# Waits carried by the instructions behind them, and a bf16 rounding constant, in a fused decoder layer on eight cores

## The chip, the cores and the metric

The kernel runs on the 8 cores of one Trainium2 chip. The batch of 128 sequences is split so that each core computes 16 of them. The cores exchange nothing. The metric is the device time of the slowest core, in microseconds (us).

## What is computed

A decoder layer with the norm behind each part: self attention with a relative time bias, cross attention, and a gated feed-forward network whose operands are rounded to FP4 in blocks of 16. Cut to what matters:

```python
x = layernorm(x + self_attention(x))              # x is (128, 128, 256), 16 heads of 16
x = layernorm(x + cross_attention(x, ctx))        # ctx is (128, 128, 256)
h = silu(fp4_linear(x, w_gate)) * fp4_linear(x, w_up)      # 704 wide
x = layernorm(x + fp4_linear(h, w_down))

def fp4_quant_dequant(x):
    scale = maximum(max(abs(xb)) / 6, 1e-12)      # xb: blocks of 16
    q = GRID[searchsorted(MID, abs(xb / scale))] * sign(xb) * scale   # GRID 0 .5 1 1.5 2 3 4 6
```

## The kernel before

The program is written by hand, engine by engine, in the five functions under `block.sync`, `block.tensor`, `block.scalar`, `block.gpsimd` and `block.vector`. Each engine works through its own list in order. There is no scheduler: the order of the calls is the order of the queue. Engines meet through named semaphores (`SEMS`). A producer ends its instruction with `then_inc`, and a consumer calls `wait_ge` ahead of its own. In the kernel before, each `wait_ge` is an instruction of its own in the consumer's queue. `at_least` (L187) is a `wait_ge` that is left out for a count of zero. It protects buffers that are used again, and so it is mostly fulfilled long before it is reached.

The work has three stretches.

**Stage one** (loop over `i` in 17 passes, one sequence of self attention each). PE projects queries and keys, multiplies them once for the row maxima, transposes the maxima, multiplies again in three split parts and applies the exponentials to the values. DVE takes the maxima in two halves (`maxima`, L951), computes the low parts of queries and keys (L927, L932) and of values (L1029), inverts the denominators (L957) and normalises the context (L963). For `i` below 12 DVE also rounds one piece of 384 columns of the feed-forward weights to FP4 (`scale_blocks`, L908 to L913; `rounding_constants`, L917 and L918; the addition at L1022), and POOL finishes the piece (L818, L819).

**Between the stages** the 16 tiles of the second attention's keys and values are projected (`keys_values`, in the groups of `MEM_TILES`). PE projects a tile, ACT copies its high part and prepares a later tile, DVE computes its low part.

**Stage two** (loop over `r` in 20 steps) is a pipeline of five parts over five different sequences: first norm (`o`), scores (`sc`), context (`cx`), gate and up (`ga`), down (`dn`). In one step DVE adds the residual of the cross attention (`r_n`, L1041), takes its statistics (L1045), the maxima of the next scores (L951, twice), normalises (L1053) and then rounds the normalised row to FP4. The class `Rounding` issues that as `maxima` L1062, `nudge` L1067, `reciprocal` L1072, `scales` L1075, `divide` L1080, `exponents` L1084, `constants` L1089, `add` L1093, then a subtraction (L1214) and the scaling (L1219). The same ten steps for the two halves of the hidden row `h` (352 columns each) are interleaved with them. ACT then copies the high part (L723), POOL subtracts it (L879), PE transposes both parts (L357), projects the first norm's context (L292), and computes gate and up (L298) and the cross attention's output (L292), which the next step's `r_n` reads.

Nearly every DVE instruction of the rounding reads what an earlier one wrote. `mark` raises the semaphore `dve_step` and `ready` waits for it, so that each such pair has a `wait_ge` between them:

```python
def mark(ins):
    links[0] += 1
    ins.then_inc(s["dve_step"], 1)
    return links[0]

def ready(count):
    dve.wait_ge(s["dve_step"], count)
```

The FP4 rounding itself adds and takes off a constant of 1.5 * 2^22 times the value's power of two. `exponents` masks the exponent bits of the divided value as uint32, and `constants` takes the maximum with 1 and multiplies. The buffers of the constant are `wmagic` (weights), `xm_c` (x) and `hm` (h), all fp32.

Of the kernel before, what the change touches and what calls it, by code (L numbers as in the profile page):

```python
# [5 lines left out]
ALU = mybir.AluOpType  # L6
# [4 lines left out]
BF16 = mybir.dt.bfloat16  # L11
U32 = mybir.dt.uint32

CORES = 8
P = 128
D = 256
# [10 lines left out]
HALF = I // 2  # L27
# [8 lines left out]
PARTS = ((0, 0), (0, 1), (1, 0))  # L36
EXPONENT = 0x7F800000
ROUND_HALF = 1.5 * 2.0 ** 22
# [7 lines left out]
PIECE = 3 * P  # L46
# [27 lines left out]


def build(nc, xt, x, ctxt, w_self, w_cross, w_ffn, small, out):

    ctx_dram = nc.dram_tensor("ctx_dram", (H, TILES * P * HD), F32, kind="Internal").ap()
    es = ExitStack()
    with es:  # L80
        def sb(name, shape, dt=F32):
            return es.enter_context(nc.sbuf_tensor(name, shape, dt))
# [15 lines left out]
        wnorm = sb("wnorm", [P, PIECES, PIECE])  # L98
        wmagic = sb("wmagic", [P, 2, PIECE])
        wblock = sb("wblock", [P, PIECES, 3, PIECE // BLK])  # L100
# [61 lines left out]
        xn_c = sb("xn_c", [P, D])  # L162
        xm_c = sb("xm_c", [P, D])
        xs_c = sb("xs_c", [P, 3, D // BLK])
# [5 lines left out]
        hh = sb("hh", [P, 2, HALF])  # L170
        hm = sb("hm", [P, 2, HALF])
        hs = sb("hs", [P, 2, 3, HALF // BLK])
# [8 lines left out]
        def blocks(ap):  # L181
            return ap.rearrange("p (n e) -> p n e", e=BLK)

        def spread(ap):
# [87 lines left out]
        @block.tensor  # L272
        def _(pe):
            def heads_project(to, w, src, first, n, biased, continued=False):
# [301 lines left out]
        @block.scalar  # L576
        def _(act):
            def copy_queries(side, src, part=0):
# [207 lines left out]
        @block.gpsimd  # L786
        def _(pool):
            links = [0]
# [100 lines left out]
        @block.vector  # L889
        def _(dve):  # L890
            links = [0]
# [10 lines left out]
            def link(ins):  # L902

                ready(mark(ins))
# [10 lines left out]
            def rounding_constants(norm, magic):  # L915

                link(dve.tensor_scalar(magic.bitcast(U32), norm.bitcast(U32), EXPONENT, None, ALU.bitwise_and))  # L917
                return mark(dve.tensor_scalar(magic, magic, 1.0, ROUND_HALF, ALU.max, ALU.mult))  # L918
# [136 lines left out]
            class Rounding:  # L1055
# [26 lines left out]
                def exponents(self):  # L1082
                    ready(self.done)
                    self.done = mark(dve.tensor_scalar(self.magic.bitcast(U32), self.norm.bitcast(U32), EXPONENT, None,  # L1084
                                                       ALU.bitwise_and))
# [254 lines left out]
```

## Time and profile before

| | |
|---|---|
| median of 3 runs | 505.67 us (505.32 to 507.29) |
| span of the profiled execution, slowest core (core 6) | 504.1 us |
| own time of the profiled execution | not listed apart from its span |
| span of the other cores | 496.3 to 504.0 us |
| instructions on one core | 17347 |
| busy: PE / DVE / ACT / POOL | 81% / 77% / 62% / 38% of the span |

The span runs from the first to the last instruction of a core. The median is 1.6 us longer than it. "Busy" counts compute instructions only, and waits are not counted. In the chain of waits a piece named `DVEq`, `ACTq` or `POOLq` is an instruction of that engine's sequencer, here a wait that stands alone, and "issue" is time in which nothing shown held the engine.

### The profile page before, as it was taken

The page shows a single profiled execution, that of the slowest core. Times are in us where ns is not written, and L with a number is a line of the kernel's source. Part 1 is how long each engine was busy: PE and PEld are TensorE (multiplying, and loading weights), DVE is VectorE, ACT ScalarE, POOL GpSimd, SP SyncE. Part 2 cuts the span into 40 slices and gives each one's busy share as a digit, 9 for nine tenths or more (in the row PEclk, how much of TensorE's full clock was granted, in tenths as well). Part 3 has the DMA queues.
Part 4 walks back from the last instruction along what each step waited for, and adds up shares of the span by engine and source line. Part 5 has one row for each costly group of instructions (what it writes and reads, how often), then busy time and mean ns, then how long its engine had stood idle before and what let it go on. Part 6 is the DMA issues. An engine that isn't in the chain of part 4 may idle for free.

```text
span 504.1 us, 17347 instructions; the slowest of 8 cores (496.3 to 504.1 us)
## 1 busy us (share of the span) xinstructions
PE 406.3 (81%) x5892; PEld 294.3 (58%) x5892; DVE 387.8 (77%) x988; ACT 312.0 (62%) x595; POOL 191.0 (38%) x319
## 2 busy tenths in 40 slices
PE   2699898988888867869878978887887898786863
PEld 1467575756567755646656755665665565564532
DVE  3788989898732334488998898999889899888880
ACT  2378787878847573555766666576666666654232
POOL 1032313131102431116545644654563564455411
PEclk9999999999979998799999899999989999999997
DMA  7922121212622100011011011101101100000000
GB/s 205 306 102 23 14 23 15 23 14 24 133 63 29 44 22 22 2 23 23 3 33 34 12 24 33 34 2 34 34 1 33 34 13 2 12 13 12 2 11 21
DMA packets 42325, 19.00 MB, mean 38 GB/s; under 512 B 34048, under 2 KB 40192, under 8 KB 42112
## 3 DMA queue, kind: packets, MB, share of 16 engines
q1 hardware_dynamic: 42240, 17.90, 15.4%
q8 instruction: 49, 0.80, 0.7%
q14 instruction: 36, 0.29, 0.2%
HBM read 13.70 MB, written 4.19 MB: 35 GB/s over the span
## 4 chain that ended last, share of the span: by engine, by line
PE 39%; DVE 28%; issue 18%; ACT 7%; POOL 3%; DMA 2%; DVEq 1%; ACTq 0%; POOLq 0%; SPq 0%
PE scores L298 10%; DVE mx L951 8%; PE work L292 5%; PE work L282 4%; PE work L351 3%; PE work L345 3%; PE work L357 2%; PE scores L311 2%; PE work L475 2%; DMA xt_a<-xt 2%; PE scores L357 2%; PE work L298 2%; DVE q L927 1%; POOL xq L879 1%; DVE wnorm L913 1%
## 5 line engine op out<-in xcount | busy, mean ns | idle before, releaser
L951 DVE TENSOR_REDUCE mx<-scores 128x8 bf16<-128x1024 f32 x64 | 76.1, 1214 | 0.9 <-PE scores L311 0.9
L298 PE MATMUL scores<-wgu,xqt 128*128 128x352 f16 x384 | 62.3, 312 | 1.8 <-ACT xqt L736 1.8
L590 ACT ACTIVATE e<-scores 128x1024 f32<-128x1024 f32 x64 | 62.3, 1034 | 1.8 <-PE scores L328 1.6
L298 PEld LDWEIGHTS scores<-wgu,xqt 128*128 128x128 f16 x384 | 37.4, 98 | 20.9 <-issue 2.4
L580 ACT ACTIVATE q<-work,qk_scale 128x256 f16<-128x256 f32 x96 | 40.2, 474 | 13.7 <-PE work L527 10.4
L345 PE MATMUL work<-e,v 128*32 128x128 f32 x1024 | 41.8, 298 | 5.5 <-issue 3.0
L475 PE MATMUL work<-wdn,hqt 128*128 128x256 f16 x288 | 37.8, 280 | 9.4 <-ACT hqt L763 9.4
L615 ACT ACTIVATE scores<-bias_kq 128x1024 f32<-128x1024 f32 x32 | 32.8, 1024 | 17.3 <-DVE mx L951 17.2
L818 POOL TENSOR_TENSOR wnorm<-wnorm,wmagic 128x384 f32<-128x384 f32 x12 | 11.9, 996 | 72.7 <-DVE wnorm L1022 72.7
L763 ACT ACTIVATE hqt<-work 128x768 f16<-128x768 f16 x32 | 24.2, 807 | 22.3 <-PE work L357 22.3
L475 PEld LDWEIGHTS work<-wdn,hqt 128*128 128x128 f16 x288 | 26.7, 100 | 16.5 <-issue 11.7
L597 ACT ACTIVATE mt<-work 128x512 bf16<-128x512 bf16 x32 | 19.0, 593 | 26.9 <-PE work L335 26.9
L345 PEld LDWEIGHTS work<-e,v 128*32 128x32 f32 x1024 | 27.9, 116 | 12.9 <-issue 11.1
L282 PE MATMUL work<-xt_a,wself 128*128 128x128 f16 x384 | 32.6, 237 | 0.0
L873 POOL TENSOR_TENSOR x<-x,x 128x256 f16<-128x256 f32 x16 | 11.6, 722 | 48.7 <-ACT x L777 48.7
L879 POOL TENSOR_TENSOR xq<-xq 128x256 f16<-128x256 f32 x16 | 10.8, 672 | 48.0 <-ACT xq L723 48.0
L850 POOL TENSOR_TENSOR hq<-tg,hs 128x352 f32<-128x352 f32 x30 | 26.3, 877 | 6.0 <-POOL tg L848 5.5
L848 POOL TENSOR_TENSOR tg<-tg,hm 128x352 f32<-128x352 f32 x30 | 28.0, 934 | 1.4 <-DVE tg L1093 1.4
L1106 DVE SCALAR_TENSOR_TENSOR hh<-th,scores 128x352 f32<-128x352 f32 x32 | 16.5, 516 | 15.3 <-ACT th L693 15.3
L282 PEld LDWEIGHTS work<-xt_a,wself 128*128 128x128 f16 x384 | 27.7, 107 | 0.0
L857 POOL TENSOR_TENSOR hq<-hq 128x352 f16<-128x352 f32 x30 | 25.6, 854 | 3.9 <-ACT hq L699 3.1
L357 PE MATMUL scores<-ident,x 128*128 128x128 f16 x64 | 6.5, 228 | 23.3 <-ACT e L590 18.3
(164 smaller groups left out, 1064.2 us busy)
## 6 DMA issues: line engine op xcount, KB each, us to landing
wraw<-w_ffn SPq DMA_DIRECT2D x3, 768.0 KB, 16.4
xt_a<-xt SPq DMA_DIRECT2D x4, 512.0 KB, 15.6
x_o<-x SPq DMA_DIRECT2D x16, 128.0 KB, 2.6
ctx_dram<-ctx SPq DMA_DIRECT2D x16, 128.0 KB, 4.3
wraw<-ctxt SPq DMA_DIRECT2D x4, 512.0 KB, 9.1
att<-ctx_dram SPq DMA_DIRECT2D x16, 128.0 KB, 3.0
out<-y_sb SPq DMA_DIRECT2D x16, 128.0 KB, 1.7
wself<-w_self SPq DMA_DIRECT2D x2, 512.0 KB, 8.8
```

Of the source, the lines that this page charges most:

```text
L282: ins = pe.matmul(to[:, cols], w[:, w_part, c // KC, kc, (c % KC) * P:(c % KC + 1) * P], src[:, x_part, kc, :], start=(not biased and kc = ...
L298: ins = pe.matmul(to[:, 0:width], lhs[:, x_part, c, :], w(w_part, c), start=(c == 0 and n == 0), stop=(c == KC - 1 and n == len(PARTS) - 1))
L345: ins = pe.matmul(to[c0:c0 + ROWS, (h // 4) * P:(h // 4 + 1) * P], a.v[:, side, h, :], a.e[:, g, idx, :], start=True, stop=True)
L357: ins = pe.transpose(to16[:, (first + c) * P:(first + c + 1) * P], src[:, part, c * P:(c + 1) * P], ident16[:, :])
L475: ins = pe.matmul(bank[0][:, 0:D], hqt16[:, h_part, c * P:(c + 1) * P], wdn[:, w_part, c, :], start=(n == 0 and c == 0), stop=(n == len(PA ...
L580: ins = act.activation(flat(a.q[:, side, part, m, :, :]), src[:, 0:KC * P], ACT.Copy, scale=qk_scale[:, m:m + 1])
L590: act.activation(t.e[:, 2 * pair:2 * pair + 2, :, :].rearrange("p g h n -> p (g h n)"), scores[:, 2 * pair:2 * pair + 2, :].rearrange("p g ...
L615: return act.activation(scores[:, 2 * pair:2 * pair + 2, :].rearrange("p g (h n) -> p (g h) n", n=P), table[:, :].unsqueeze(1).broadcast_t ...
L848: link(pool.tensor_tensor(tg[:, half, :], tg[:, half, :], hm[:, half, :], ALU.subtract))
L850: pool.tensor_tensor(blocks(hq[:, half, :]), blocks(tg[:, half, :]), spread(hs[:, half, 0, :]), ALU.mult).then_inc(s["hf" + str(half)], 1)
L857: pool.tensor_tensor(hq16[:, 1, to], hq[:, half, :], hq16[:, 0, to], ALU.subtract)\
L951: dve.tensor_reduce(at[:, 2 * pair:2 * pair + 2, :, 0], scores[:, 2 * pair:2 * pair + 2, :].rearrange("p g (h k) -> p g h k", k=P), AX_X, ...
```

## The change

A small class `Carried` is laid over the engine objects of PE, ACT, POOL and DVE. Its `wait_ge` only remembers the wait. If one is already remembered, that older one is issued as an instruction of its own. The next compute instruction takes the remembered wait with it (`_wait_ge`). So of a group of waits ahead of an instruction the last rides on the instruction, and those ahead of it stay instructions of their own. SP's list is as before. The order of the compute instructions on every engine, and what each waits for, stay the same.

In the built program the waits that are instructions of their own go from 972 to 433 on PE, from 915 to 417 on ACT, from 1165 to 246 on DVE, and from 425 to 119 on POOL. As many ride on compute instructions instead.

The second part: the rounding constant is stored as bf16. Its mask is applied to the upper 16 bits of each fp32 value, read with a step of two, and the constant step then works in place on bf16. The addition and subtraction that use it take one fp32 and one bf16 operand.

```diff
+class Carried:
+    def __init__(self, engine):
+        self.engine, self.wait = engine, None
+    def wait_ge(self, sem, count):
+        if self.wait:
+            self.engine.wait_ge(*self.wait)
+        self.wait = sem, count
+    def carry(self, ins):
+        if self.wait:
+            ins._wait_ge(*self.wait)
+            self.wait = None
+        return ins
+    def matmul(self, *a, **k):
+        return self.carry(self.engine.matmul(*a, **k))
...
-EXPONENT = 0x7F800000
+EXPONENT = 0x7F80
...
-        wmagic = sb("wmagic", [P, 2, PIECE])
+        wmagic = sb("wmagic", [P, 2, PIECE], BF16)
-        xm_c = sb("xm_c", [P, D])
+        xm_c = sb("xm_c", [P, D], BF16)
-        hm = sb("hm", [P, 2, HALF])
+        hm = sb("hm", [P, 2, HALF], BF16)
...
+        def upper(ap):
+            return ap.bitcast(U16).rearrange("p (n two) -> p n two", two=2)[:, :, 1]
...
         @block.tensor
-        def _(pe):
+        def _(engine):
+            pe = Carried(engine)
...
-                link(dve.tensor_scalar(magic.bitcast(U32), norm.bitcast(U32), EXPONENT, None, ALU.bitwise_and))
+                link(dve.tensor_scalar(magic.bitcast(U16), upper(norm), EXPONENT, None, ALU.bitwise_and))
```

`block.scalar`, `block.gpsimd` and `block.vector` get the same two lines as `block.tensor`, and `exponents` of the class `Rounding` the same edit as `rounding_constants`.

## Rows read from the trace of the kernel before

**Rows 1.** The page: busy time of the engines; the chain that ended last.
```profile
PE 406.3 (81%) x5892; PEld 294.3 (58%) x5892; DVE 387.8 (77%) x988; ACT 312.0 (62%) x595; POOL 191.0 (38%) x319
...
PE 39%; DVE 28%; issue 18%; ACT 7%; POOL 3%; DMA 2%; DVEq 1%; ACTq 0%; POOLq 0%; SPq 0%
```

**Rows 2.** Busy time in stage one's DVE-bound part and in stage two.
```profile
20.00:112.00 92.00, 79.97 (x1582) 58.27 (x1580) 81.71 (x184) 71.28 (x118) 26.29 (x32) 1.00 0.23 50
...
200.00:460.00 260.00, 214.31 (x2852) 153.98 (x2853) 227.93 (x622) 164.90 (x325) 127.44 (x214) 0.97 0.08 19
```

**Rows 3.** Chain of waits, stage one, one pass: start us, us, what.
```profile
107.11 0.03 issue
107.13 0.02 DVEq L900
107.15 0.05 issue
107.20 0.19 DVE wblock L909
```

**Rows 4.** Timeline of DVE, stage one: start us, us, operation [idle before <-releaser].
```profile
103.89 2.35 DVE L951 TENSOR_REDUCE mx<-scores 128x8 bf16<-128x1024 f32 x2
...
108.62 0.36 DVE L917 TENSOR_SCALAR wmagic<-wnorm 128x384 uint32<-128x384 uint32 x1 [0.17 <-DVE wnorm L913]
...
111.89 0.42 DVE L963 TENSOR_TENSOR ctx<-work,rden 128x256 f32<-128x256 f32 x1 [0.17 <-DVE rden L957]
112.23 1.22 DVE L951 TENSOR_REDUCE mx<-scores 128x8 bf16<-128x1024 f32 x1
```

**Rows 5.** Chain of waits, stage two, from one step's x rounding to PE.
```profile
298.68 0.68 POOL xq L879
...
315.51 0.02 ACTq L721
315.53 0.04 issue
315.57 0.02 ACTq L191
315.59 0.04 issue
315.63 0.42 ACT xq L723
...
316.10 0.08 issue
...
316.19 0.68 POOL xq L879
316.87 0.25 issue
```

**Rows 6.** Chain of waits between the stages.
```profile
163.73 0.14 issue
163.86 0.81 PE work L298 x6
...
167.19 0.82 PE work L298 x6
...
175.18 0.25 issue
```

**Rows 7.** Groups of instructions by line: busy us, mean ns of one.
```profile
L1022 DVE TENSOR_TENSOR wnorm<-wnorm,wmagic 128x384 f32<-128x384 f32 x12 | 6.7, 557 | 1.1
L1053 DVE TENSOR_SCALAR x<-r_n,mv_n,rstd_n 128x256 f32<-128x256 f32 x16 | 6.6, 412 | 1.5 <-POOL rstd_n L827 1.1
L1084 DVE TENSOR_SCALAR xm_c<-xn_c 128x256 uint32<-128x256 uint32 x16 | 4.7, 293 | 0.4
L917 DVE TENSOR_SCALAR wmagic<-wnorm 128x384 uint32<-128x384 uint32 x12 | 4.3, 360 | 2.0 <-DVE wnorm L913 1.7
```

**Rows 8.** Timeline, stage two: the division of h's two halves, a POOL subtraction.
```profile
312.90 0.69 POOL L873 TENSOR_TENSOR x<-x,x 128x256 f16<-128x256 f32 x1 [3.13 <-ACT x L777]
312.97 0.99 DVE L1080 TENSOR_TENSOR tg<-hh,hs 128x352 f32<-128x352 f32 x1
...
317.79 0.48 DVE L1080 TENSOR_TENSOR tg<-hh,hs 128x352 f32<-128x352 f32 x1
```

**Rows 9.** PE: twelve small transposes in the chain; the mean of one.
```profile
306.83 0.83 PE work L357 x12
...
L357 PE MATMUL work<-ident,hq 128*128 128x128 f16 x192 | 13.3, 218 | 5.2 <-POOL hq L857 2.3 <-DVE mv_f L1049 1.5
```

More of the change, by code:

```diff
@@ L11 @@
 BF16 = mybir.dt.bfloat16
-U32 = mybir.dt.uint32
+U16 = mybir.dt.uint16
 CORES = 8
@@ L73, with transpose, activation, memset @@
 ).split()
+class Carried:
[12 more added lines that the diff above has]
+        return self.carry(self.engine.matmul(*a, **k))
+    def transpose(self, *a, **k):
+        return self.carry(self.engine.transpose(*a, **k))
+    def activation(self, *a, **k):
+        return self.carry(self.engine.activation(*a, **k))
+    def memset(self, *a, **k):
+        return self.carry(self.engine.memset(*a, **k))
+    def tensor_copy(self, *a, **k):
+        return self.carry(self.engine.tensor_copy(*a, **k))
+    def tensor_scalar(self, *a, **k):
+        return self.carry(self.engine.tensor_scalar(*a, **k))
+    def tensor_tensor(self, *a, **k):
+        return self.carry(self.engine.tensor_tensor(*a, **k))
+    def scalar_tensor_tensor(self, *a, **k):
+        return self.carry(self.engine.scalar_tensor_tensor(*a, **k))
+    def tensor_reduce(self, *a, **k):
+        return self.carry(self.engine.tensor_reduce(*a, **k))
+    def reciprocal(self, *a, **k):
+        return self.carry(self.engine.reciprocal(*a, **k))
+    def bn_stats(self, *a, **k):
+        return self.carry(self.engine.bn_stats(*a, **k))
+    def bn_aggr(self, *a, **k):
+        return self.carry(self.engine.bn_aggr(*a, **k))
 def build(nc, xt, x, ctxt, w_self, w_cross, w_ffn, small, out):
@@ L576, in _ @@
         @block.scalar
-        def _(act):
+        def _(engine):
+            act = Carried(engine)
             def copy_queries(side, src, part=0):
@@ L786, in _ @@
         @block.gpsimd
-        def _(pool):
+        def _(engine):
+            pool = Carried(engine)
             links = [0]
@@ L889, in _ @@
         @block.vector
-        def _(dve):
+        def _(engine):
+            dve = Carried(engine)
             links = [0]
@@ L1083, in exponents @@
                     ready(self.done)
-                    self.done = mark(dve.tensor_scalar(self.magic.bitcast(U32), self.norm.bitcast(U32), EXPONENT, None,
+                    self.done = mark(dve.tensor_scalar(self.magic.bitcast(U16), upper(self.norm), EXPONENT, None,
                                                        ALU.bitwise_and))
```

## The prediction
> **What bounds the kernel now.** I read the page first. No engine is full, and the chain that ended last is PE 39%, DVE 28% and "issue" 18% [rows 1]. So about a fifth of the span is time between instructions, and the change aims at a part of it. The busy time by stretch comes next: DVE is busy 81.7 of 92 us in stage one up to 112 us and 227.9 of 260 us in stage two, and PE 80.0 and 214.3 [rows 2]. Then I read the chain in order of time, to see what a dependent pair pays.
>
> In stage one the chain stays on DVE. Where an instruction reads what the last one wrote, the chain shows 0.03 us of issue (the semaphore arrives), 0.02 us of a wait instruction, 0.05 us of issue, and only then the next operation [rows 3]: some 0.10 us, in which DVE does nothing. With two waits in front it is 0.17 us [rows 4], so a second wait costs 0.07 us although it is long fulfilled. One pass lasts 112.23 - 103.89 = 8.34 us [rows 4].
>
> In stage two the period is 316.19 - 298.68 = 17.51 us [rows 5]. The loop is one serial path through four engines: PE's cross attention output, DVE from `r_n` to the scaled `xq`, ACT's copy, POOL's subtraction, PE's transposes, the first norm's projection, gate and up, and round again. ACT's entry has two waits and costs 0.02 + 0.02 + 0.04 + 0.02 + 0.04 = 0.14 us, POOL's ends with 0.08 us of issue behind its wait, and PE starts 0.25 us after POOL's end [rows 5]. Between the stages PE starts 0.14 us after its releaser where the late wait is the last of its group, and 0.25 us where a fulfilled one follows [rows 6]. So one more wait costs PE 0.11 us.
>
> **What a carried wait is worth.** For a single late wait on DVE, the 0.03 us of semaphore travel stays. From below the gain is the wait instruction itself, 0.02 us. From above it is that and the 0.05 us behind it, 0.07 us [rows 3]. I take 0.05 us. The reason is in the ACT rows: one wait instruction follows the other after 0.04 us, and the copy follows the last one after the same 0.04 us [rows 5]. So this time looks like fetching and decoding any instruction, which can be done ahead if the wait is held with the instruction. Where a late wait is followed by a fulfilled one, the late one still stands alone and one whole slot goes: 0.07 us on DVE, 0.06 on ACT, 0.11 on PE. POOL's single wait goes from 0.13 us to some 0.05, and I take 0.08.
>
> The Trainium skill has two descriptions that would differ here. Perfetto Trace Analysis, section DVE / Act Engine Instruction, has an instruction pushed into a wait queue while the sequencer goes on decoding. By that rule the whole 0.07 us can go. Vector Engine (DVE) Microarchitecture Reference, section 1.2, has the semaphore wait issued before the opcode is read. By that rule only the instruction's own time goes, and the total would be that of the first rival below. The trace has no carried wait, so it shows neither.
>
> **The bf16 constant.** `constants` has one source, and in fp32 its form takes 293 ns for 256 columns and 360 for 384 [rows 7], so (360 - 293) / 128 = 0.52 ns a column. No 16-bit copy from SBUF stands in DVE's rows, so the gain lies between nothing and all of the 0.52 ns a column. I take half of it, 0.26 ns: 0.10 us for 384 columns, 0.09 for 352, 0.07 for 256. `exponents` keeps its count of columns, and I take its time as unchanged. If the step of two cost it the fast form, it would run as the plain forms do, 557 ns for 384 and 412 for 256 [rows 7]: 0.20 and 0.12 us more. The additions are one column per cycle before and after: nothing. The subtractions on POOL are hidden behind its idle time.
>
> By the Trainium skill, VectorE: DVE Perf Modes, section The perf-mode tier table, a scalar operation runs four elements per cycle in bf16 against two in fp32. An estimate from its figures for 2048 elements, (1227 - 693) / 2048, is 0.26 ns too. The sum would be the same by it.
>
> **The sum.**
> - Stage one, 11 passes (92 / 8.34). On DVE's path are five single waits (before L909, L910, L913, L918, L1022), 0.25 us; two double ones (before L917 and L963), 0.14 us; and `constants`, 0.10 us. Together 0.49 us a pass, 5.4 us. ACT is busy 71.3 and PE 80.0 of the 92 us [rows 2], so both can follow to 7.85 us a pass.
> - The last four passes round no weights. Three waits late on DVE or ACT a pass, 0.3 us: 0.9 us together over three periods.
> - Between the stages a tile takes 167.19 - 163.86 = 3.33 us [rows 6]. ACT saves a slot of 0.06, DVE 0.05 and PE 0.07 of its 0.14. That is 0.18 us for ten tiles that are waited for: 1.8 us.
> - Stage two, a step: `r_n` has two waits, 0.07. Five single links (into L1045, into L1062, once through the interleaved L1067 and L1072, into L1084 and L1089) at 0.05 make 0.25. `constants` counts for x (0.07) and for h's first half, which DVE does in between (0.09): 0.16. ACT saves 0.06, POOL 0.08, and PE 0.11 at the transposes. Together 0.73 us. With 260 / 17.51 = 15 steps this is 10.9 us. PE's own stretch is dense and gives nothing.
> - The tail of 44 us has the same links with less beside them: 44 / 17.51 x 0.73 = 1.8 us. The start has some 6 links, 0.3 us.
>
> 5.4 + 0.9 + 1.8 + 10.9 + 1.8 + 0.3 = 21.1 us of the profiled 504.1 us gives 483.0. The median stands 1.6 us above that span, and I carry this over: **484.6 us**.
>
> No wait is added, no instruction moved. What becomes late next in stage two is PE: its transposes of `xq` would then follow the query projection with less room.
>
> **The rivals.**
> 1. *The carried wait holds the sequencer*, and the instruction is only decoded once it is fulfilled. Then each of the seven links of a stage one pass gives 0.02 us, with the constant 0.24 us x 11 = 2.6; a step of stage two gives 8 x 0.02 + 0.05 (PE) + 0.16 = 0.37, x 15 = 5.6; the rest 2. That is 10 us: 495.5. For it: the trace has no carried wait. Against it: ACT's equal 0.04 us. Chance 0.26.
> 2. *A collision ends.* The division of h's first half takes 0.99 us and that of the second 0.48. It starts 0.07 us after a POOL subtraction of 0.69 us did [rows 8], and seems held by it. Both get earlier, DVE by 4 x 0.05 + 0.07 = 0.27 us, POOL by 0.11 (PE) + 2 x 0.06 (ACT) + 0.06 = 0.29. If DVE gets in first, a step loses 0.51 us more, 7.7 us in 15: 477. Chance 0.12. The rows place both shifts so close that the present order is likelier.
> 3. *PE drains at each carried wait* (slower). Now a wait instruction is done while earlier matmuls stream. If a matmul that carries one, and the weight load with it, were checked only when the array is empty, each would expose what streaming hides: a transpose takes 218 ns from start to end, and twelve in a row 0.83 / 12 = 0.07 us each [rows 9], so 0.15 us, and up to 0.25 with the load. PE's stretch of a step has some seven such groups: 1.75 x 15 = 26 us there, and some 5 us elsewhere, where PE has slack. 484.6 + 31 = 515. It decides the sign from 21.1 / 105 = 0.20 us for each carried wait. For it: nothing in the rows. Chance 0.05.
> 4. *The masks lose their fast form*: 0.20 x 11 in stage one and (0.12 + 0.18) x 15 in stage two, 6.7 us back: 491. Chance 0.10.
>
> **How the numbers follow.** The forecast's own case has 0.44, within 480 to 489. The rest, 0.03, is that the loops beside this path hold the period and almost nothing comes out. The range reaches from the collision's end, 476, to the first rival with part of the masks' loss, 497, and leaves out the third rival, that last case and the outer ends of the first two. A measurement of this kernel can tell about 0.5%, 2.5 us, from no change. Faster has the forecast, rivals 1, 2 and 4 but for a combination of the two bad ones: 0.91. Same: 0.04. Slower: 0.05.
>
> **What would show it.** In the chain after, a dependent DVE pair should show no `DVEq` piece, and a gap of 0.05 us where it was 0.10; if it shows 0.08, rival 1 holds. A pass of stage one should last 7.85 us, and a step of stage two 16.8. `constants` should take 0.26 us for 384 columns and `exponents` 0.36 as now. The entry of PE behind POOL should fall from 0.25 to 0.14 us, and PE's groups should follow each other as closely as now. The division of h's first half tells rival 2: 0.99 us or 0.48. The prediction is wrong if the gaps stay at 0.10 us, if they shrink and the two periods do not, or if PE's busy time grows in stage two.

## The result, and the profile after

The changed kernel takes **469.27 us** (median of 4 runs, 468.84 to 470.17) against 505.5 us in the same job. The ratio is 0.9285, with a 95% interval of 0.9263 to 0.9306. It is faster, as forecast, but by 36 us where the forecast said 21. It also lies below the range, whose lower end was 476. Some executions of any kernel here are slower, with the cores of a die at a lower granted clock, and the times and ratios in this document leave them out.

The page of the changed kernel, slowest core 3 with a span of 468.3 us (its profiled execution took 470.17 us): busy time, and the chain that ended last.

```profile
PE 396.7 (85%) x5892; PEld 286.3 (61%) x5892; DVE 375.5 (80%) x988; ACT 311.4 (66%) x595; POOL 188.6 (40%) x319
...
PE 44%; DVE 21%; ACT 14%; issue 12%; DMA 4%; POOL 2%; SPq 0%; ACTq 0%; DVEq 0%; POOLq 0%
```

Against [rows 1], "issue" has gone from 18% to 12%, and DVE from 28% to 21% of a chain that is itself shorter. PE leads the chain now with 44%, ACT's share has doubled to 14%. The same two stretches as in [rows 2] by busy time (first PE, PE weight load, DVE, ACT, POOL; then granted clock, DMA share, GB/s):

```profile
20.00:112.00 92.00, 85.22 (x1709) 61.89 (x1709) 86.53 (x195) 76.11 (x127) 26.30 (x33) 0.96 0.24 47
200.00:460.00 260.00, 225.60 (x2892) 158.83 (x2890) 234.19 (x674) 168.10 (x330) 137.46 (x232) 0.99 0.07 20
```

DVE fits 195 instructions into the 92 us where it had 184, and 674 into the 260 us where it had 622. In the calls of the changed kernel every line is the line of `Carried` that issues it: L94 matmul, L97 transpose, L100 activation, L109 tensor_scalar, L112 tensor_tensor, L115 scalar_tensor_tensor, L118 reduce, L121 reciprocal, L124 and L127 the statistics, L84 a wait that stands alone. So I go by the names of the tiles. The timeline of DVE in one pass of stage one:

```profile
98.56 2.35 DVE L118 TENSOR_REDUCE mx<-scores 128x8 bf16<-128x1024 f32 x2
...
101.22 0.54 DVE L118 TENSOR_REDUCE wblock<-wraw 128x24 f32<-128x384 f32 x1
101.79 0.18 DVE L109 TENSOR_SCALAR wblock<-wblock 128x24 f32<-128x24 f32 x1
102.01 0.30 DVE L121 RECIPROCAL wblock<-wblock 128x24 f32<-128x24 f32 x1
...
102.34 0.56 DVE L112 TENSOR_TENSOR wnorm<-wraw,wblock 128x384 f32<-128x384 f32 x1
103.01 0.36 DVE L109 TENSOR_SCALAR wmagic<-wnorm 128x384 uint16<-128x384 uint16 x1
103.40 0.26 DVE L109 TENSOR_SCALAR wmagic<-wmagic 128x384 bf16<-128x384 bf16 x1
...
106.31 1.22 DVE L118 TENSOR_REDUCE mx<-scores 128x8 bf16<-128x1024 f32 x1
```

A dependent pair now stands 101.79 - 101.22 - 0.54 = 0.03 us apart, where [rows 3] had 0.10. The double wait ahead of the exponents costs 103.01 - 102.34 - 0.56 = 0.11 us, and was 0.17 [rows 4]. The exponents take 0.36 us as before [rows 7], although they now read 16-bit words with a step of two, and the constant 0.26 us, where this form took 0.36 in fp32. The pass lasts 106.31 - 98.56 = 7.75 us, and was 8.34.

In stage two, the same view of DVE over one step:

```profile
286.30 0.42 DVE L112 TENSOR_TENSOR r_n<-work,x 128x256 f32<-128x256 f32 x1 [0.31 <-PE work L94]
...
292.10 0.52 DVE L112 TENSOR_TENSOR tg<-hh,hs 128x352 f32<-128x352 f32 x1
292.53 0.89 DVE L112 TENSOR_TENSOR xn_c<-xn_c,xm_c 128x256 f32<-128x256 f32 x1
...
302.85 0.43 DVE L112 TENSOR_TENSOR r_n<-work,x 128x256 f32<-128x256 f32 x1 [0.30 <-PE work L94]
```

The step is 302.85 - 286.30 = 16.55 us, and was 17.51 [rows 5]. The division of h's first half (`tg<-hh,hs`) fell from 0.99 us [rows 8] to 0.52, but the addition behind it (`xn_c<-xn_c,xm_c`) took 0.89. The groups of instructions by line tell what that is worth (busy us, mean ns of one), first before, then after:

```profile
L1080 DVE TENSOR_TENSOR tg<-hh,hs 128x352 f32<-128x352 f32 x32 | 21.3, 666 | 0.0
...
L1093 DVE TENSOR_TENSOR xn_c<-xn_c,xm_c 128x256 f32<-128x256 f32 x16 | 7.4, 461 | 0.1
...
L1214 DVE TENSOR_TENSOR xn_c<-xn_c,xm_c 128x256 f32<-128x256 f32 x16 | 6.6, 415 | 0.1
```

```profile
L112 DVE TENSOR_TENSOR xn_c<-xn_c,xm_c 128x256 f32<-128x256 f32 x32 | 19.5, 609 | 0.1
L112 DVE TENSOR_TENSOR tg<-hh,hs 128x352 f32<-128x352 f32 x32 | 16.1, 504 | 0.0
```

A step has two of each. That is 2 x (666 - 504) = 324 ns gained and 2 x 609 - (461 + 415) = 342 ns lost. The collision with POOL's subtraction moved one operation on, and nothing came of it. POOL's subtraction itself takes 0.83 us on average in stage two now, and took 0.73.

The chain of waits of the same step shows what ends last now:

```profile
288.40 1.13 DVE mx L118
289.53 0.27 issue
289.80 0.40 PE work L97 x4
...
290.28 0.07 ACT mt L100
...
291.76 0.34 ACT x L100
...
292.15 1.03 ACT e L100
293.18 0.11 issue
293.29 0.38 PE scores L97 x4
...
302.78 0.02 DVEq L84
302.80 0.04 issue
302.85 0.44 DVE r_n L112
```

It no longer runs through the rounding of x and POOL [rows 5]. From the maxima it goes to PE's transposes, to ACT's exponentials, and then PE is dense from 293.29 to 302.75 us.

**Where the 35.8 us of span went.** I cut the spans of the two slowest cores (core 6 before, core 3 after) at the starts of the maxima.

| stretch | before | after | gain | forecast |
|---|---|---|---|---|
| start, to the first maxima | 21.0 | 20.7 | 0.3 | 0.3 |
| stage one, 12 passes | 100.1 | 93.9 | 6.2 | 5.4 |
| the next two passes | 15.4 | 15.0 | 0.4 | 0.9 with the next |
| the pass while the context is loaded | 12.9 | 9.0 | 3.9 | |
| between the stages | 32.6 | 30.7 | 1.9 | 1.8 |
| stage two, up to the last maxima | 267.3 | 249.8 | 17.5 | 10.9 |
| tail | 54.9 | 49.2 | 5.7 | 1.8 |

So three places hold the miss: stage two, the tail, and one pass. The prediction let its tail begin at 460 us, and this table at the last maxima, some 11 us earlier. The median stands 1.0 us above the span, where I had carried over 1.6. Both figures mix executions: the profiled one took 470.17 us itself, 1.8 above its span.

### The profile page after: what moved, and what is told of

Read it like the earlier page. It is cut to its first block, busy times and chain, and to the rows that moved or that the text cites. A ratio compares the mean times of both kernels' runs of the same rounds, so it can differ in the third digit from the quotient of the medians.

```text
span 468.3 us, 15085 instructions; the slowest of 8 cores (464.5 to 468.3 us)
## 1 busy us (share of the span) xinstructions
PE 396.7 (85%) x5892; PEld 286.3 (61%) x5892; DVE 375.5 (80%) x988; ACT 311.4 (66%) x595; POOL 188.6 (40%) x319
## 2 busy tenths in 40 slices
DMA packets 42309, 18.85 MB, mean 40 GB/s; under 512 B 34048, under 2 KB 40192, under 8 KB 42112
## 4 chain that ended last, share of the span: by engine, by line
PE 44%; DVE 21%; ACT 14%; issue 12%; DMA 4%; POOL 2%; SPq 0%; ACTq 0%; DVEq 0%; POOLq 0%
PE work L94 22%; PE scores L94 15%; DVE mx L118 8%; PE work L97 5%; ACT x L100 3%; ACT scores L100 3%; DMA wself<-w_self 3%; PE scores L97 2%; DVE q L115 2%; DMA wraw<-ctxt 2%; ACT e L100 2%; POOL x L112 2%; DVE r_n L112 1%; ACT v L100 1%; ACT ct L100 1%
## 5 line engine op out<-in xcount | busy, mean ns | idle before, releaser
L118 DVE TENSOR_REDUCE mx<-scores 128x8 bf16<-128x1024 f32 x64 | 76.1, 1214 | 0.4 <-PE scores L94 0.3
L94 PE MATMUL scores<-wgu,xqt 128*128 128x352 f16 x384 | 63.4, 316 | 1.1 <-ACT xqt L100 1.1
L100 ACT ACTIVATE e<-scores 128x1024 f32<-128x1024 f32 x64 | 62.3, 1035 | 2.4 <-PE scores L94 2.4
L94 PEld LDWEIGHTS scores<-wgu,xqt 128*128 128x128 f16 x384 | 37.7, 99 | 21.0 <-ACT xqt L100 1.8
L100 ACT ACTIVATE q<-work,qk_scale 128x256 f16<-128x256 f32 x96 | 40.2, 473 | 12.2 <-PE work L94 12.2
L100 ACT ACTIVATE scores<-bias_kq 128x1024 f32<-128x1024 f32 x32 | 32.8, 1024 | 16.1 <-DVE mx L118 16.0
L94 PE MATMUL work<-wdn,hqt 128*128 128x256 f16 x288 | 36.5, 274 | 7.0 <-ACT hqt L100 7.0
L94 PE MATMUL work<-e,v 128*32 128x128 f32 x1024 | 40.4, 290 | 1.5 <-ACT e L100 1.4
L100 ACT ACTIVATE hqt<-work 128x768 f16<-128x768 f16 x32 | 24.2, 808 | 20.8 <-PE work L97 20.8
L112 POOL TENSOR_TENSOR wnorm<-wnorm,wmagic 128x384 f32<-128x384 f32 x12 | 11.0, 914 | 65.9 <-DVE wnorm L112 65.9
L100 ACT ACTIVATE mt<-work 128x512 bf16<-128x512 bf16 x32 | 19.0, 592 | 24.3 <-PE work L97 24.3
L94 PEld LDWEIGHTS work<-wdn,hqt 128*128 128x128 f16 x288 | 25.8, 98 | 13.7 <-ACT hqt L100 9.8
L94 PEld LDWEIGHTS work<-e,v 128*32 128x32 f32 x1024 | 26.7, 114 | 8.8 <-issue 3.6
L112 POOL TENSOR_TENSOR x<-x,x 128x256 f16<-128x256 f32 x16 | 12.8, 800 | 47.2 <-ACT x L100 47.2
L94 PE MATMUL work<-xt_a,wself 128*128 128x128 f16 x384 | 31.2, 231 | 0.0
L115 DVE SCALAR_TENSOR_TENSOR hh<-th,scores 128x352 f32<-128x352 f32 x32 | 16.5, 516 | 15.5 <-ACT th L100 15.5
L112 POOL TENSOR_TENSOR hq<-tg,hs 128x352 f32<-128x352 f32 x30 | 27.2, 907 | 4.2
L112 POOL TENSOR_TENSOR hq<-hq 128x352 f16<-128x352 f32 x30 | 25.9, 865 | 5.7 <-ACT hq L100 5.7
L94 PEld LDWEIGHTS work<-xt_a,wself 128*128 128x128 f16 x384 | 26.5, 104 | 0.0
L112 POOL TENSOR_TENSOR xq<-xq 128x256 f16<-128x256 f32 x16 | 10.7, 671 | 38.9 <-ACT xq L100 38.9
L112 POOL TENSOR_TENSOR tg<-tg,hm 128x352 f32<-128x352 f32 x30 | 25.6, 854 | 1.1 <-DVE tg L112 1.1
L97 PE MATMUL scores<-ident,x 128*128 128x128 f16 x64 | 6.7, 230 | 21.2 <-POOL x L112 10.9
```

The costliest lines, as they stand in the source:

```text
L94: return self.carry(self.engine.matmul(*a, **k))
L97: return self.carry(self.engine.transpose(*a, **k))
L100: return self.carry(self.engine.activation(*a, **k))
L112: return self.carry(self.engine.tensor_tensor(*a, **k))
L115: return self.carry(self.engine.scalar_tensor_tensor(*a, **k))
L118: return self.carry(self.engine.tensor_reduce(*a, **k))
```

## The experiments

Times are medians, ratios those to the kernel before of the same job with their 95% interval. A pass and a step are the time between the starts of the maxima in the steady part, taken from each trace: 8.35 and 17.53 us before, 7.75 and 16.55 us after.

### The change in its parts

`e1_carry_only` is the changed kernel with the fp32 constant. `e2_bf16_only` is the kernel before with the bf16 constant alone.

```diff
-        xm_c = sb("xm_c", [P, D], BF16)
+        xm_c = sb("xm_c", [P, D])
...
-                link(dve.tensor_scalar(magic.bitcast(U16), upper(norm), EXPONENT, None, ALU.bitwise_and))
+                link(dve.tensor_scalar(magic.bitcast(U32), norm.bitcast(U32), EXPONENT, None, ALU.bitwise_and))
```

> The constant stays fp32, the waits ride on all four engines. Theory A (links: what is gained is the slot of each late wait on the path, and DVE's links are worth 0.08 us each, not 0.05): the bf16 constant is worth 0.10 us a pass x 11 and 0.16 us a step x 15, 3.5 us, so about 473 us; a stage one pass 7.85 us, a step of stage two 16.6 to 16.7. Theory B (PE: most of the gain beyond the forecast comes from PE's queue running ahead of its waits): the same total within 1 us of 470, since DVE's constants are then covered.

> The waits stay instructions of their own, the constant is bf16. Theory A: a pass 8.25 us instead of 8.35, a step 17.37 instead of 17.53, 502 us. Theory B: DVE's step is covered by PE's waits, 505 us.

Three kernels let only some engines carry their waits, all with the fp32 constant: DVE, PE, and later ACT and POOL together. For the other engines the two lines of the change are taken back:

```diff
-        def _(engine):
-            pe = Carried(engine)
+        def _(pe):
```

> Only DVE's instructions carry waits, the constant stays fp32. Theory A: a pass 7.85 us (five single links at 0.08, two double ones at 0.07, from 8.35), a step 17.06 (six links), so 505.5 - 5.5 - 7 - 3 = 490 us. Theory B: a pass 8.1 us or more and a total above 496, because PE's waits still hold the loop.

> Only PE's matmuls carry waits. Theory A: a pass stays 8.35 us (DVE's list sets it), a step loses the one slot behind POOL, 17.42, total 502 to 504. Theory B: total below 495, and the stop of PE in pass 14 (1.1 to 3.5 us before) is gone.

> Only ACT's and POOL's instructions carry waits, fp32 constant. Theory A: 0.06 us for ACT's and 0.08 for POOL's entry of a step, 17.39 us a step, a pass stays 8.35, pass 15 to 16 gets 0.6 us shorter; the stop in pass 14 stays; total 502. Rival (what is left of the gain, 2 to 3 us, is theirs): a step at 17.25 and less, total below 500.

| kernel | time | ratio | pass | step |
|---|---|---|---|---|
| DVE carries | 486.33 | 0.9631 [0.9605, 0.9657] | 7.86 | 16.95 |
| PE carries | 495.2 | 0.9806 [0.9787, 0.9825] | 8.35 | 17.42 |
| ACT and POOL carry | 497.89 | 0.9853 [0.9828, 0.9877] | 8.35 | 17.29 |
| all carry, fp32 | 474.15 | 0.9393 [0.9369, 0.9417] | 7.86 | 16.67 |
| bf16 alone | 503.93 | 0.998 [0.9966, 0.9994] | 8.25 | 17.46 |
| the change | 469.27 | 0.9285 [0.9263, 0.9306] | 7.75 | 16.55 |

Theory A has the pass right in all of these, and the steps within 0.11 us (16.95 where 17.06 was expected with DVE alone, 17.29 against 17.39 with ACT and POOL). It missed the totals by up to 7 us, most with PE alone (495.2 against 502 to 504). There theory B was right that PE's stop (taken up below) would go; its totals for DVE alone and for all four engines were wrong. With ACT and POOL alone the rival had the total right (below 500).

The pass belongs to DVE alone: 0.49 us by its waits, 0.10 by the constant. The step is shared: 0.58 DVE, 0.11 PE, 0.24 ACT and POOL, 0.07 to 0.12 the constant. In the step these nearly add up (0.93 for the carries one by one, 0.86 together). In the totals, 18.7 + 9.9 + 7.4 = 36.0 us one by one stand against 30.9 together. Cut by the same stretches, the slowest cores show where these 5 us are counted twice. In stage two DVE, PE, and ACT with POOL gain 9.2, 3.2 and 5.8 us one by one, 18.1 in sum, against 15.7 together. In the tail it is 2.8, 1.0 and 1.8, 5.6 in sum, against 3.1. Part of that are single longer steps, which come and go: bf16 alone has several steps of 18.85 us, and gains only 1.1 us where eleven passes of 0.10 and fifteen steps of 0.07 make 2.2.

### The links by themselves

`e7_links_alone` is the changed kernel, in which the waits of `ready` on `dve_step` are instructions of their own again. All other waits are as in the change, also the two of a pass's waits on `dve_step` that are written without `ready` (ahead of the division and of the exponents).

```diff
-                dve.wait_ge(s["dve_step"], count)
+                if dve.wait:
+                    dve.engine.wait_ge(*dve.wait)
+                    dve.wait = None
+                dve.engine.wait_ge(s["dve_step"], count)
```

> The changed kernel, with DVE's waits for its own instructions (dve_step) as instructions of their own again and all others carried. Theory A: DVE's own links carry most of DVE's share; a pass goes back to 8.2 us, a step to 17.0 or 17.1, total 484 to 488. Rival: what DVE gains comes from its waits for other engines; total below 474.

481.37 us, ratio 0.9535 [0.9503, 0.9568]. The pass is 8.03 to 8.13 us and the step 16.99 to 17.35. The rival, below 474 us, is refuted, and the total is still 3 us below what theory A expected. The timeline of DVE has the gap back:

```profile
103.84 0.54 DVE L118 TENSOR_REDUCE wblock<-wraw 128x24 f32<-128x384 f32 x1
104.48 0.18 DVE L109 TENSOR_SCALAR wblock<-wblock 128x24 f32<-128x24 f32 x1
```

104.48 - 103.84 - 0.54 = 0.10 us against 0.03. So a link is worth 0.07 us. The four links of a pass that stand alone again make 4 x 0.07 = 0.28 us, and the pass went from 7.75 to 8.03. In the total, the links of `ready` are worth 481.37 - 469.27 = 12.1 us.

### The pass in which PE stopped

Only PE's list was changed in `e3_carry_pe`, and one pass near 137 us of the span went from 11.46 (median of the cores) to 7.69 us, with no other pass changed. In the kernel before, the timeline of PE on core 6 has a hole there that no semaphore explains:

```profile
136.90 0.40 PE L311 MATMUL scores<-k,q 32*128 32x128 f16 x8
140.25 1.94 PE L345 MATMUL work<-e,v 128*32 128x128 f32 x32 [2.95 <-issue]
```

Busy time by stretch shows the DMA engines full in it (share 1.00, 323 GB/s):

```profile
137.20:140.30 3.10, 0.15 (x8) 0.16 (x8) 2.05 (x3) 1.52 (x3) 0.67 (x1) 0.86 1.00 323
```

The queues from 130 to 142 us: the four context loads of 512 KB, and two packets of the queue that brings instructions:

```profile
q1 hardware_dynamic: 4448, 2.34, 89.9%
q8 instruction: 2, 0.03, 1.5%
...
wraw<-ctxt SPq DMA_DIRECT2D x4, 512.0 KB, 9.1
```

The packets of that queue fit the holes. PE stops in this pass on seven of the eight cores of the kernel before, and resumes 1.0 to 1.5 us after a packet of 16 KB of queue 8 has landed (on core 6 it landed at 139.10 us, and PE resumes at 140.25). On core 5, which does not stop, the packet had landed at 133.63 us, and the next one began at 140.04.

My theory was that PE had come to the end of the instructions it holds while the next ones stood behind these loads. Three experiments test it. `e4_spread_before` issues the four loads one a pass in the kernel before, and `e5_spread_after` does it in the changed kernel:

```diff
-                    for n in range(TILES // XT_LOAD):
-                        tiles = slice(n * XT_LOAD, (n + 1) * XT_LOAD)
-                        sp.dma_start(mem_t[:, tiles, :], ctxt[:, tiles]).then_inc(s["mem_in" + str(n)], 16)
+                if i >= PIECES:
+                    n = i - PIECES
+                    tiles = slice(n * XT_LOAD, (n + 1) * XT_LOAD)
+                    sp.dma_start(mem_t[:, tiles, :], ctxt[:, tiles]).then_inc(s["mem_in" + str(n)], 16)
```

> The kernel before, with the four transfers of the context issued one a pass (passes 12 to 15) instead of all at once in pass 12. Theory C (DMA): PE's stop of 1.1 to 3.5 us in pass 14, in the middle of matmuls that wait for nothing, is its code that arrives late behind those transfers; pass 14 then takes 7.7 us on every core instead of 7.8 to 13.8, and the total falls by 4 to 6 us, to about 500.5. Theory D (place in the list): the stop belongs to the place in PE's list; it stays and the total is 505.

> The same edit on the changed kernel. Theory C: pass 14 takes 7.5 us on every core instead of 7.5 to 9.05, total 467.8. Theory D: no difference from 469.3.

`e12_pe_padded` keeps the carried waits of PE, and puts one more wait, fulfilled from the start, ahead of its groups, until PE's list has 971 waits of its own where the kernel before has 972:

```diff
     def wait_ge(self, sem, count):
         if self.wait:
             self.engine.wait_ge(*self.wait)
+        elif self.extra:
+            self.engine.wait_ge(*self.extra)
```

> PE alone carries its waits, and a fulfilled wait stands as an instruction of its own ahead of each group, so that PE's list has 971 such instructions, as the kernel before had 972. Theory F (length): PE's stop in pass 14 went away because the shorter list reaches another place when its code is fetched; with the old length it comes back, pass 14 at 9 to 13 us on most cores, total 500 to 503. Rival G (carrying itself): pass 14 stays at 7.7 us, and the total is 495 to 497.

| kernel | time | ratio | this pass, median and longest core |
|---|---|---|---|
| before | 505.5 | 1 | 11.46 / 13.78 |
| PE carries | 495.2 | 0.9806 [0.9787, 0.9825] | 7.69 / 8.38 |
| PE carries, list as long as before | 499.6 | 0.9886 [0.986, 0.9912] | 11.06 / 13.96 |
| before, loads spread | 500.09 | 0.9905 [0.9874, 0.9937] | 7.69 / 7.69 |
| after | 469.27 | 0.9285 [0.9263, 0.9306] | 8.32 / 9.05 |
| after, loads spread | 469.26 | 0.9295 [0.9266, 0.9324] | 7.49 / 7.50 |

The padded kernel has the hole back in the same place on five of its cores, with no other pass changed. The timeline of PE on its slowest core, 5:

```profile
140.20 1.93 PE L96 MATMUL work<-e,v 128*32 128x128 f32 x31 [3.32 <-issue]
```

There too PE resumes 1.3 to 1.5 us after such a packet. So the stop needs both: the transfers close together, and a certain place in PE's list. The change moves the second, by the 539 instructions that are gone from the list. The changed kernel keeps a smaller hole of 0.85 us on core 3, at 134.82 us. To take that away too made the pass even on all cores, as theory C expected, but gave no measured difference in the time, as theory D did (0.9295 against 0.9285, intervals overlap).

### The order of the waits in a group

`Carried` lets the last wait of a group ride. Often `at_least` stands last, for a buffer that has long been free, and the late wait stands alone ahead of it. `e6_late_last` issues the waits of `at_least` alone, ahead of the remembered one.

```diff
-            if count > 0:
+            if count > 0 and getattr(eng, "wait", None):
+                eng.engine.wait_ge(s[name], count)
+            elif count > 0:
```

> The changed kernel, with the buffer waits (at_least) issued alone ahead of the remembered wait, so that the wait that is late rides on the instruction and the fulfilled one stands alone. Theory A (slots): the two double links of a pass lose 0.07 us each, a pass 7.6 us; in a step the entries of ACT lose 0.06 us each and PE's maxima transposes 0.1 to 0.2, a step 16.2 us; total 461 to 463. Rival: the order of the waits of a group does not matter, 469.

> The changed kernel with both edits: buffer waits alone ahead of the late one, and the context's transfers one a pass. Theory A and C together: pass 14 takes 7.35 us on every core, a step 16.40; total 465 to 466. Rival: the stop in pass 14 is made up for by the slowest core's place elsewhere, 466.9 as without the second edit.

`e6_late_last`: 466.85 us, 0.9252 [0.9221, 0.9284], pass 7.61, step 16.40. The pass is as expected. The step (16.2) and the total (461 to 463) are not, and the interval just overlaps that of the changed kernel. `e11_late_last_spread`, which has the spread loads too: 465.59 us, 0.9221 [0.92, 0.9242], as expected. Against the changed kernel with spread loads (469.26 us) it differs by the order of the waits alone, and there the intervals lie apart. In the chain of `e6_late_last`, the transposes of the maxima follow DVE by 0.05 us, where the changed kernel had 0.27:

```profile
301.47 1.13 DVE mx L118
302.59 0.05 issue
302.64 0.40 PE work L97 x4
```

### Which loop sets the step

`e8_pool_x_short` is the kernel before, and `e9_pool_x_short_after` the changed one, with one of POOL's subtractions cut from 256 columns to one. It is the one for the first norm's row (L873), which lies beside the division of h's first half [rows 8]. The subtraction of `xq` (L879), which the chain of [rows 5] runs through, stays whole. The low part of the first norm's row is left out.

```diff
-                    pool.tensor_tensor(x1_16[:, 1, :], x1[:, o % 3, :], x1_16[:, 0, :], ALU.subtract)\
+                    pool.tensor_tensor(x1_16[:, 1, 0:1], x1[:, o % 3, 0:1], x1_16[:, 0, 0:1], ALU.subtract)\
```

> The kernel before, with POOL's subtraction of the first norm's low part cut from 256 columns to 1 (the low part of x1 is left at zero, so the work of that operation is left out). Theory E (collision): that POOL operation is what holds DVE's division of h's first half; it falls from 0.99 to 0.52 us or less, nothing else takes its place, and a step goes from 17.53 to about 17.05, where the loop through the exponentials sets it; total 498. Rival: the division is slow for another reason, it stays at 0.99 and a step at 17.53.

> The changed kernel with POOL's subtraction for x of stage two cut to one column (0.83 us before, about 0.23 after; the low part of x is left out, so the output differs). In the kernel before this cut took a step from 17.53 to 17.06 us, so POOL's subtraction lay on the loop that set the step. Theory A (in the changed kernel the loop has moved to the maxima, PE's transposes, ACT's mt, v, x and e and PE's query projection): the step stays within 0.1 us of 16.55, and the total within 2.5 us of 469.3. Theory B (the loop still runs through the DVE rounding of x and POOL): the step falls by 0.5 us or more as before, to 16.05 or less, and the total to about 461. A value between says that both loops are within 0.3 us of each other.

Before: 498.31 us, 0.9858 [0.984, 0.9876], step 17.53 to 17.06, all as theory E expected. The timeline of DVE in `e8_pool_x_short`:

```profile
292.99 0.52 DVE L1081 TENSOR_TENSOR tg<-hh,hs 128x352 f32<-128x352 f32 x1
293.43 0.42 DVE L1094 TENSOR_TENSOR xn_c<-xn_c,xm_c 128x256 f32<-128x256 f32 x1
```

The division takes 0.52 us instead of 0.99, and the addition behind it stays at 0.42. So it was POOL's subtraction that held the division, and that alone was worth 0.47 us a step. The chain of `e8_pool_x_short` no longer runs through the rounding of x: it goes through PE's transposes of the maxima, ACT's exponentials and PE, as it does in the changed kernel. So before the change this second loop took 17.06 us or less.

After: 467.3 us, 0.9251 [0.9236, 0.9265], step 16.55 to 16.34. The addition fell from 0.61 us on average to 0.42, and the gain is 0.21 us, between the 0.1 of theory A and the 0.5 of theory B. From the start of `r_n` to that of `xq` the cut saves the same in both kernels, 8.50 to 8.02 us before and 7.81 to 7.34 after (timelines of DVE). Before, the step follows by all of it, after by less than half. So the rounding of x no longer sets the step. The chain keeps its form, through the maxima and ACT's exponentials. PE's entries in it are 0.03 and 0.06 us shorter, and its dense stretch 0.11 us. What in the cut shortens them is not shown: PE transposes what this subtraction writes, and the rounding of x ends earlier too. So the loop has changed, as theory A says, but it still gives way by 0.21 us when POOL has less to do. Several versions end close together: 16.40 with the late wait last, 16.34 here, 16.33 in `e14_warm_swap`.

### The tail

In the kernel before, the last down projection (18 matmuls) ran at a low clock on the slowest core (granted clock 0.57 in this stretch) and on five others; on cores 0 and 2 it took 2.13 us. In `e11_late_last_spread` it was low on six cores too (0.55 on the slowest). In the changed kernel it was 1.00, and 2.14 us on all eight. `e13_warm` adds matmuls of no use to `e11_late_last_spread`.

```diff
-                    stay_warm(ident16[:, :], wgu[:, 0, 0, 0:4 * P], 26 if ga is not None else 22)
+                    stay_warm(ident16[:, :], wgu[:, 0, 0, 0:4 * P], 26 if ga is not None else 24)
...
+                if r == STEPS - 1:
+                    stay_warm(ident16[:, :], wgu[:, 0, 0, 0:4 * P], 5)
```

`e14_warm_swap` changes in it also the order of the two waits ahead of `r_n` and `r_o`, so that the late one rides:

```diff
+                    dve.wait_ge(s["wo_n"], cx + 1)
...
-                    dve.wait_ge(s["wo_n"], cx + 1)
```

> The version with the late wait last and the context's transfers spread, with two more 512-column matmuls of no use in the last step and five more between the last transposes and the last down projection. There the last 18 matmuls took 3.81 us at half the granted clock, in the changed kernel 2.15 at the full one. Theory C (a part of the tail is the clock of the last projection and nothing else): the 18 matmuls take 2.15 us, the stretch behind the last maxima is 1.5 us shorter, total about 464. Rival D (the extra matmuls delay the projection by what they take, or the clock doesn't rise): no gain or up to 1 us longer.

> As e13, and the late wait is the carried one also at DVE's two sites with both waits for the norm's and the output's buffers. If the late one at each of these is the producer of the data, a slot of 0.07 us a site comes off the step where it lies on the loop: 15 x 0.07 = 1 us, total about 463. If the loop runs elsewhere (theory A above), there is no difference from e13.

`e13_warm`: 464.69 us, 0.92 [0.9185, 0.9215]. Timeline of PE, first in `e11_late_last_spread`, then in `e13_warm`:

```profile
455.32 3.81 PE L94 MATMUL work<-wdn,hqt 128*128 128x256 f16 x18 [1.67 <-ACT hqt L100]
```

```profile
453.75 1.24 PE L94 MATMUL work<-wgu,ident 128*128 128x512 f16 x5
455.58 2.14 PE L94 MATMUL work<-wdn,hqt 128*128 128x256 f16 x18 [0.59 <-ACT hqt L100]
```

The matmuls fell from 3.81 to 2.14 us, on all eight cores, and the tail of the slowest core from 49.7 to 48.4. The total fell by 0.9 us; against `e11_late_last_spread`, the intervals overlap. `e14_warm_swap`: 463.74 us, 0.9176 [0.9161, 0.9192], step 16.40 to 16.33. That is one slot of 0.07 us a step, 15 x 0.07 = 1.05, and the two medians of one job are 0.95 apart. Their intervals overlap slightly. It is the fastest version of this study, 5.5 us below the changed kernel.

## Why the prediction was wrong in size, point by point

The direction and the mechanism held: the slots of the wait instructions go. The size did not. Of the 14.7 us of span that the sum lacked, stage two has 6.6, the tail 3.9, the pass with PE's stop and its neighbours 3.4, and stage one 0.8. The terms behind them were a link's price, the number of links in a step, a stop that was no term, and a tail that was costed by the rate of a step.

**A link on DVE (the step that missed first).** The prediction took 0.05 us for a single link, halfway between 0.02 and 0.07. The gap went from 0.10 to 0.03 us: the whole upper bound. By the Trainium skill, Perfetto Trace Analysis, section DVE / Act Engine Instruction, the instruction waits in a queue and the sequencer goes on decoding, which gives the whole 0.07; the trace agrees, with a gap of 0.03 us and no `DVEq` piece in it. With 0.07, stage one's pass has 5 x 0.07 + 2 x 0.07 + 0.10 = 0.59 us, which is what it gained (8.34 to 7.75). Over the stretch the table has 6.2 us against 5.4 forecast. Rival 1, with the second of the two descriptions that the prediction named, is refuted by the same rows, and with it goes the upper end of my range.

**The constant.** 0.26 us for 384 columns was forecast and measured, and the exponents kept their 0.36 us. Rival 4 is refuted. A pass gained 0.10, as forecast. A step gained 0.07 to 0.12 of the 0.16 in the sum.

**Stage two (10.9 forecast, 17.5 measured).** The steady step gained 0.98 us, not 0.73: over 15 steps 14.7 us. By the experiments 0.58 of it is DVE, where the sum had 0.07 + 0.25 = 0.32, and five links of 0.07 in place of 0.05 bring that only to 0.42. ACT and POOL gave 0.24 where I had 0.14. PE gave 0.11, as forecast. The rest are waits that the sum had not counted. From the start of `r_n` to that of `xq` it is 315.06 - 306.56 = 8.50 us in the kernel before and 305.63 - 297.62 = 8.01 with DVE's waits carried (timelines of DVE). That is seven slots of 0.07 us, where the sum has five: the wait for `rstd_n` ahead of the normalisation (L1053) and a second slot in the interleaved scale steps were missing. With the slot ahead of `r_n` it is 0.56 us. The other 2.8 us are steps of the kernel before that were longer than 17.5, two of them on core 6 with a stretch at half the granted clock, 1.2 GHz. Busy time by stretch of the kernel before, with the granted clock behind POOL:

```profile
368.00:371.60 3.60, 3.60 (x38) 3.14 (x38) 3.50 (x11) 1.90 (x5) 2.48 (x3) 0.53 0.02 5
```

The changed kernel's steady steps are all 16.55 us. Why its clock doesn't fall there was not tested.

The loop has changed too. The sum took slots off the loop through the rounding of x, which set the step before. `e8_pool_x_short` and the chain after show the other one, through ACT's exponentials: at most 17.06 us before and 16.55 after. The prediction had no term for it.

**The pass with PE's stop (3.9 us of span, not in the sum).** I had costed the removed instructions by their slots only. That 539 fewer of them also shift the place in PE's list that meets the transfers was no step of the prediction. The loads spread and the padded list show it: 505.1 - 500.1 = 5.0 us by the one, 499.6 - 495.2 = 4.4 us by the other. It was readable before: the hole of 2.95 us ended by "issue" stands in the trace, and the prediction had looked at the pass as one of three like the others.

**Between the stages** the forecast held, 1.8 and 1.9 us, but not in its parts, and that is luck. It had 0.5 us for DVE, 0.7 for PE and 0.6 for ACT. One by one they gave 1.0, 0.5 and, with POOL, 0.5.

**The tail (1.8 forecast, 5.7 measured).** The rate of a step was the wrong measure. The chains of the last rounding and the last projection, before and after:

```profile
477.84 0.53 DVE hh L1106
...
489.20 0.51 ACT hq L699
...
494.66 3.69 PE work L475 x18
```

```profile
446.86 0.53 DVE hh L115
...
455.98 0.51 ACT hq L100
...
460.89 2.15 PE work L94 x18
```

From the first product of h to ACT's copy it was 11.36 us and is 9.12: 2.2 us. Half of that, 1.15 us, lies between the start of the maxima of h's first half and that of its division (2.28 us before, 1.13 after), where four slots of 0.07 us would give 0.28. The timelines of DVE and POOL there, first before, then after:

```profile
479.68 1.74 POOL L857 TENSOR_TENSOR hq<-hq 128x352 f16<-128x352 f32 x2
...
479.71 0.85 DVE L1067 TENSOR_SCALAR hs<-hs 128x22 f32<-128x22 f32 x1
```

```profile
448.52 0.21 DVE L109 TENSOR_SCALAR hs<-hs 128x22 f32<-128x22 f32 x1
```

An operation on 22 values took 0.85 us beside POOL's subtractions and takes 0.21, and the scale operation on as many values behind it took 0.58 and takes 0.11. So a collision with POOL ended here. No run tests it. What is left of the 2.2 us I put down to the links of both halves, which have nothing else to do beside them, and to the constants. The projection took 3.69 - 2.15 = 1.5 us less, by the clock. The first 5 us behind the last maxima gave 0.7 (5.34 to 4.64 us by the same chains, up to ACT's copy of `xq`), the statistics and copies the rest.

**The collision (rival 2).** Its condition came true, and its price did not: the division ran in 0.52 us, and the addition behind it took the loss. As DVE's list is dense, an operation that starts 0.4 us later still meets the same 0.8 us of POOL. I had priced only the operation that I looked at. The price itself was right for the collision's real end: without POOL's subtraction the step of the kernel before fell by 0.47 us, where rival 2 has 0.51.

**PE (rival 3)** shows no draining. Its busy time in the same 260 us grew from 214.3 to 225.6 us, which the prediction had named as a sign of being wrong. But more of the work falls into that stretch now: over the whole kernel the same 5892 matmuls took 406.3 us and take 396.7, and PE's carried waits alone took 9.9 us off the time, 4 to 5 of them by its stop.

**What binds now** is not what the forecast named. It said PE's transposes of `xq` would come next. The chain shows the maxima, ACT's exponentials and PE, and cutting POOL's subtraction of the first norm's row still gains 0.21 us a step.

## What to carry to other kernels

Let the instruction carry its wait wherever a semaphore stands between two short operations of one engine, and put the late wait last in its group, so that it is the one that rides: a slot here was 0.07 us on DVE, and 0.22 on PE behind the maxima. Count a chain's links in the tail by themselves, and look there for short operations that take long beside POOL's. When instructions are removed or added, look for the holes that no semaphore explains, and at what the DMA queues do in them: those can appear or vanish with the length of a list alone.

## What the chip showed that I had not expected

- PE stood still for 1.1 to 4.1 us on seven cores before (2.95 on core 6), and for 3.32 us on the slowest core of the padded kernel, waiting for no semaphore, while the DMA engines were full. Spreading 2 MB over four passes took it away. That the missing thing is code is inferred: from the length of the list, from the load, and from PE resuming 1.0 to 1.5 us after a 16 KB packet of an instruction queue landed. The trace does not say whose queue that is.
- One DVE operation in a step paid some 0.4 to 0.5 us for a POOL subtraction beside it, whichever came to lie there: the division (0.99 us instead of 0.52) or the addition (0.89 instead of 0.42). The sum of the two stayed the same within 0.02 us a step. In `e7_links_alone` it was the constant of x, which has one source (0.73 instead of 0.23). Only without the POOL operation did the loss go.
- The last 18 matmuls took 3.69, 2.15, 3.81 and 2.14 us on the slowest core of four versions. The long ones ran at a granted clock of 0.57 and 0.55, mostly the lower level of 1.2 GHz. In the last version seven more matmuls of 512 columns stood ahead of them, and all eight cores ran them at 2.4 GHz, where six of eight had not. The changed kernel did so without these.
- The exponents' mask took 0.36 us for 384 columns, as 32-bit words or as 16-bit words with a step of two.
